# Causal attention on one core: 64-row matmul pairs instead of zero-padded operands, and a new order of the hand-overs between the engines

### Which function is being tuned?

```python
xn = layernorm(x)
q, k, v = xn @ Wq + bq, xn @ Wk + bk, xn @ Wv + bv
e = einsum('qhd,khd->hqk', q, k) / sqrt(64)
e = where(key < query, e, -1e30)
a = softmax(e, over keys) * (query > 0)
out = x + (a @ v) @ Wu + bu
```

### What does the change do?

Only `causal_attention` is changed. Its parts are:

- The zero padding is gone. `xT` and `k` hold two samples or two heads in the lower and upper 64 rows, and each matmul of queries, keys, values and scores becomes a pair that contracts over 64 rows each, one on rows 0 to 63 and one on rows 64 to 127, into two PSUM banks. The heads in `sc` and `pr` are therefore in the order even heads, odd heads (`HEAD_ORDER`).
- Queries and keys of one pair of heads are moved out of PSUM by one engine: VectorE in steps 0 and 2 of a group, ScalarE in steps 1 and 3. The values of two samples are moved by one ScalarE copy every other step.
- The value bias and the output bias are folded into one row that is computed once at the start and added to `h` when the layer norm has read it; the scale of the scores moves into the queries; the factor `later` moves into the normalisation, which drops one small VectorE instruction.
- The exponentials of ScalarE are split, five heads before the copy of the transposed probabilities and three at the end of the step. The copy `uT` moves from ScalarE to VectorE. `outT` has two buffers. The input transposes, the output projection and its transposes sit in other steps of the group than before.

The new lines, with the removed ones left out where the kernel above shows them:

```diff
+HEAD_ORDER = [2 * (c % HPAIRS) + c // HPAIRS for c in range(HEADS)]
...
-        xpad = p.sb("xpad", [P, 2, CG // 2, 2, TOK])
-        q = p.sb("q", [P, 2, HPAIRS, CG, TOK])
-        kpad = p.sb("kpad", [P, 2, HPAIRS, CG, 2, TOK])
+        xT = p.sb("xT", [P, 2, CG // 2, TOK])
+        q = p.sb("q", [P, 2, HPAIRS, 2, CG // 2, TOK])
+        k = p.sb("k", [P, 2, HPAIRS, 2, CG // 2, TOK])
...
+        outT = p.sb("outT", [P, 2, HPAIRS, CG, TOK])
...
+        QK_AHEAD = CG + 2
+        QK_ON_VECTOR = (0, 2)
+        EARLY = 5
...
+        def qk_at(n, slot, b):
+            return (n + 1, 1 - slot, b + 2) if b < 2 else (n + 2, slot, b - 2)
+        def keep_qk(eng, n, slot, b):
+            group, kslot, hp = qk_at(n, slot, b)
+            eng.wait_ge(s.qk_psum, CG * n + b + QK_AHEAD + 1)
+            eng.wait_ge(s.scores, count(CG * (group - 1)))
+            made = PS[:, 0:2, :].rearrange("p b (w x) -> p w b x", w=2)
+            return [(dst[:, kslot, hp].rearrange("p b m t -> p b (m t)"), made[:, w], bqk[:, w, hp:hp + 1])
+                    for w, dst in ((0, q), (1, k))]
...
-                nc.gpsimd.memset(xpad[:], 0.0).then_inc(s.zeroed, 1)
-                nc.gpsimd.memset(kpad[:], 0.0).then_inc(s.zeroed, 1)
...
-                dve.wait_ge(s.zeroed, 2)
+                nc.vector.tensor_scalar(bqk[:, 0, :], bqk[:, 0, :], D ** -0.5, None, ALU.mult).then_inc(s.scaled, 1)
+                dve.wait_ge(s.bvT_psum, 1)
+                nc.vector.tensor_copy(bvT[:].rearrange("p a t -> p (a t)"), PS[:, 0, :]).then_inc(s.bvT, 1)
+                dve.wait_ge(s.const_psum, 1)
+                nc.vector.tensor_copy(bias[:], PS[:, 1, D:2 * D]).then_inc(s.bu_row, 1)
+                dve.wait_ge(s.bu_row, 1)
+                nc.vector.scalar_tensor_tensor(out=bias[:], in0=PS[:, 1, 0:D], scalar=later[:, 0:1], in1=bias[:],
+                                               op0=ALU.mult, op1=ALU.add).then_inc(s.bias, 1)
+                dve.wait_ge(s.bias, 1)
+                dve.wait_ge(s.scaled, 1)
...
                     if there(t):
...
+                        e = b % 2
                         dve.wait_ge(s.exp, t + 1)
...
+                        nc.vector.reciprocal(tot[:, e], tot[:, e]).then_inc(s.recip, 1)
                         dve.wait_ge(s.recip, t + 1)
...
+                        nc.vector.scalar_tensor_tensor(out=pr[:, e], in0=pr[:, e], scalar=later[:, 0:1],
+                                                       in1=spread(tot[:, e], 2, TOK), op0=ALU.mult, op1=ALU.mult)\
                             .then_inc(s.norm, 1)
...
+                    if there(CG * (n + 2)) and b == 2:
...
+                        dve.wait_ge(s.v_psum, count(2 * (n + 1)))
+                        nc.vector.tensor_copy(xT[:, slot].rearrange("p a t -> p (a t)"), PS[:, 7, 0:CG // 2 * TOK])\
+                            .then_inc(s.xT, 1)
+                    if there(CG * (n - 1)) and b == 3:
+                        dve.wait_ge(s.uT_psum, n)
+                        dve.wait_ge(s.u_psum, count(n - 1))
+                        nc.vector.tensor_copy(uT[:].rearrange("p a t -> p (a t)"), PS[:, 7, :]).then_inc(s.uT, 1)
                     if there(t + 2):
+                        e = b % 2
                         dve.wait_ge(s.scores, t + 3)
...
+                        dve.wait_ge(s.exp, count(t + 1))
+                        nc.vector.tensor_tensor(sc[:, e], PS[:, 2:4, :].rearrange("p a (h t) -> p (a h) t", t=TOK),
+                                                spread(mask[:], 1, HEADS), ALU.add).then_inc(s.masked, 1)
                         dve.wait_ge(s.masked, t + 3)
...
+                        nc.vector.tensor_reduce(nmax[:, e], sc[:, e], AX.X, ALU.max, negate=True).then_inc(s.nmax, 1)
+                    if there(t + QK_AHEAD) and b in QK_ON_VECTOR:
+                        for (dst, src, col), scale in zip(keep_qk(dve, n, slot, b), (D ** -0.5, 1.0)):
+                            nc.vector.tensor_scalar(dst, src, scale, col, ALU.mult, ALU.add).then_inc(qk_kept[b], 1)
...
+                    if there(CG * (n + 3)) and b == 1:
...
+                        hf = h[:, bass.ds(CG * (n + 3), CG), :]
+                        nc.vector.tensor_tensor(hf, hf, spread(bias[:], 1, CG), ALU.add).then_inc(s.biased, 1)
...
                     if there(t - 1):
+                        oslot, ob = (slot, b - 1) if b else (1 - slot, CG - 1)
                         act.wait_ge(s.o_psum, t)
...
+                        act.wait_ge(s.uT_psum, count(n - 1 if b else n - 2))
+                        nc.scalar.activation(outT[:, oslot, :, ob, :], PS[:, 6, :].rearrange("p (a t) -> p a t", t=TOK),
                                              ACT.Copy).then_inc(s.outT, 1)
+                    if there(CG * n) and b % 2 == 0:
+                        act.wait_ge(s.v_psum, 2 * n + b // 2 + 1)
+                        nc.scalar.activation(v[:, slot, b:b + 2, :], PS[:, 0:2, :], ACT.Copy).then_inc(v_kept[b // 2], 1)
                     if there(t + 1):
...
                         act.wait_ge(s.nmax, t + 2)
                         act.wait_ge(s.prT_psum, count(t))
...
+                        act.wait_ge(s.norm, count(t))
+                        exponentials(t, b, range(0, EARLY))
                     if there(t):
                         act.wait_ge(s.prT_psum, t + 1)
+                        act.wait_ge(s.o_psum, t)
                         nc.scalar.activation(prT[:], PS[:, 4:6, :].rearrange("p a (h t) -> p (a h) t", t=TOK),
                                              ACT.Copy).then_inc(s.prT, 1)
...
+                    if there(t + QK_AHEAD) and b not in QK_ON_VECTOR:
+                        for (dst, src, col), scale in zip(keep_qk(act, n, slot, b), (D ** -0.5, 1.0)):
+                            nc.scalar.activation(dst, src, ACT.Identity, bias=col, scale=scale).then_inc(qk_kept[b], 1)
+                    if there(t + 1):
+                        exponentials(t, b, range(EARLY, HEADS)).then_inc(s.exp, 1)
...
+                for hp in range(HPAIRS):
+                    mm = nc.tensor.transpose(PS[:, 0, hp * P:(hp + 1) * P], bv[:, hp * P:(hp + 1) * P], ident[:])
+                mm.then_inc(s.bvT_psum, 1)
+                pe.wait_ge(s.bvT, 1)
+                for hp in range(HPAIRS):
+                    nc.tensor.matmul(PS[:, 1, 0:D], bvT[:, hp, :], wu[:, hp, :], start=(hp == 0), stop=(hp == HPAIRS - 1))
+                nc.tensor.matmul(PS[:, 1, D:2 * D], bu[:].broadcast_to([P, P]), ident[:, 0:D], start=True, stop=True)\
+                    .then_inc(s.const_psum, 1)
+                pe.wait_ge(s.bias, 1)
...
                     if there(t + 2):
...
+                        kslot, kb = (slot, b + 2) if b < 2 else (1 - slot, b - 2)
+                        if b == 2:
+                            for which in range(CG):
+                                pe.wait_ge(qk_kept[which], 2 * (n + 2))
                         pe.wait_ge(s.masked, t + 2)
                         for hp in range(HPAIRS):
...
+                            for a in range(2):
+                                rows = slice(64 * a, 64 * a + 64)
+                                mm = nc.tensor.matmul(PS[:, 2 + a, hp * TOK:(hp + 1) * TOK],
+                                                      q[rows, kslot, hp, kb % 2, kb // 2, :],
+                                                      k[rows, kslot, hp, kb % 2, kb // 2, :], start=True, stop=True)
                         mm.then_inc(s.scores, 1)
                     if there(t):
                         pe.wait_ge(s.norm, t + 1)
...
+                    if there(t + QK_AHEAD):
+                        group, kslot, hp = qk_at(n, slot, b)
+                        pe.wait_ge(s.xT, group + 1)
+                        if b % 2 == 0:
+                            pe.wait_ge(v_kept[b // 2], groups(n + 1))
+                            if not there(CG * n):
+                                pe.wait_ge(qk_kept[(b - 1) % CG], 2 * groups(n + 2))
+                        else:
+                            pe.wait_ge(qk_kept[b - 1], 2 * groups(n + 2 if b == 1 else n + 3))
+                        for which in range(2):
+                            for a in range(2):
+                                rows = slice(64 * a, 64 * a + 64)
+                                mm = nc.tensor.matmul(PS[:, a, 256 * which:256 * (which + 1)],
+                                                      wqk[rows, which, hp * P:(hp + 1) * P],
+                                                      xT[rows, kslot].rearrange("p m t -> p (m t)"), start=True, stop=True)
+                        mm.then_inc(s.qk_psum, 1)
+                    if there(CG * (n + 2)) and b == 1:
...
+                    if there(CG * (n - 1)) and b == 2:
...
+                    if there(CG * (n - 1)) and b == 3:
...
                     if there(t):
                         pe.wait_ge(s.prT, t + 1)
...
+                        if b % 2 == 0:
```

(103 more changed lines are left out.)

59 lines of the change are left out of this document (2 added, 57 removed).

### Where does the old version spend its time?

One profiled execution on the slowest core, in us unless ns is written; L12 is line 12 of the kernel. 1 busy time (PEld: TensorE's weight loads), 2 busy tenths in 40 slices (PEclk: granted clock), 3 DMA queues, 4 the chain that ended last, 5 costly groups with the idle time before them and its releaser, 6 DMA issues. The chain is left out here.

```text
span 6182.6 us, 131197 instructions
## 1 busy us (share of the span) xinstructions
PE 5881.6 (95%) x49448; PEld 2494.5 (40%) x49448; DVE 5418.1 (88%) x9486; ACT 5116.0 (83%) x7455; POOL 223.7 (4%) x212
## 2 busy tenths in 40 slices
PE   8979999999999999999999999999998799999978
PEld 4543333333333333333333333333333556666633
DVE  5549999999999999999999999999998588888877
ACT  2229999999999999999999999999997478888844
POOL 0000000000000000000000000000000300000011
PEclk9989999999999999999999999999999999999989
DMA  5311111111111111111111111111111000000000
GB/s 108 66 26 30 34 33 32 32 34 34 32 32 33 32 34 34 32 32 33 33 35 32 32 32 34 33 34 32 32 32 55 0 1 0 0 0 0 1 9 19
DMA packets 194182, 181.48 MB, mean 29 GB/s; under 512 B 43458, under 2 KB 176802, under 8 KB 184226
## 3 DMA queue, kind: packets, MB, share of 16 engines
q1 hardware_dynamic: 193570, 172.92, 11.0%
HBM read 88.93 MB, written 71.30 MB: 26 GB/s over the span
## 5 line engine op out<-in xcount | busy, mean ns | idle before, releaser
L837 ACT ACTIVATE l_tiles<-l_qs,l_nxh 128x1024 f32<-128x1024 f32 x3584 | 3783.2, 1139 | 272.8 <-PE banks L867 240.5
L867 PE MATMUL banks<-l_tiles,l_window 128*32 128x512 f32 x32768 | 3604.7, 594 | 61.9 <-ACT l_tiles L837 44.6
L781 DVE TENSOR_SCALAR l_tiles<-l_qs,l_xT 128x1024 f32<-128x1024 f32 x4608 | 3188.7, 745 | 127.5 <-PE banks L867 118.2
L867 PEld LDWEIGHTS banks<-l_tiles,l_window 128*32 128x32 f32 x32768 | 1017.6, 110 | 2456.4 <-issue 2228.3
L1331 ACT ACTIVATE ca_pr<-ca_sc,ca_nmax 128x128 f32<-128x128 f32 x1024 | 396.0, 389 | 2.3
L1371 PE MATMUL banks<-ca_kpad,ca_q 128*128 128x256 f32 x1024 | 242.1, 379 | 0.6 <-issue 0.6
L99 POOL TENSOR_TENSOR l_ln_rstd<-l_ln_var,l_ln_minus_half 128x2 f32<-128x2 f32 x64 | 81.1, 1267 | 4141.3 <-DVE l_ln_var L734 4141.3
L684 DVE SCALAR_TENSOR_TENSOR banks<-banks,l_xterm,l_terms 128x128 f32<-128x128 f32 x768 | 222.2, 349 | 4.4 <-PE banks L867 4.4
L1371 PEld LDWEIGHTS banks<-ca_kpad,ca_q 128*128 128x128 f32 x1024 | 192.1, 190 | 67.3 <-issue 47.5
L702 DVE TENSOR_TENSOR l_a<-l_a,l_den 128x512 f32<-128x512 f32 x256 | 175.1, 684 | 43.4 <-issue 43.4
L879 PEld LDWEIGHTS banks<-l1w_ident,l_a 128*128 128x128 f32 x1024 | 108.3, 141 | 234.6 <-issue 231.8
(11 more groups left out here) (263 smaller groups left out, 5423.1 us busy)
## 6 DMA issues: line engine op xcount, KB each, us to landing
l_bounce<-l_a SPq DMA_DIRECT2D x1024, 64.0 KB, 2.0
l_eT<-l_bounce SPq DMA_DIRECT2D x256, 256.0 KB, 3.0
tok_taps<-tok_h SPq DMA_DIRECT2D x192, 64.0 KB, 2.0
tok_xin<-in_x_rows_dram SPq DMA_DIRECT2D x32, 255.9 KB, 7.1
tok_xin<-in_x_rows_dram SPq DMA_DIRECT2D x16, 256.0 KB, 6.1
out_dram<-h SPq DMA_DIRECT2D x16, 256.0 KB, 2.6
rtw_wr<-in_rt_wr_dram SPq DMA_DIRECT2D x1, 2064.0 KB
exw_select_f<-in_ex_select_dram SPq DMA_DIRECT2D x1, 1024.0 KB, 6.8
```

The source lines that it names most:

```text
L781: nc.vector.tensor_scalar(tiles[:, m, c, :], qs[:, j, :], xT[:, j, 0, key:key + 1], 0.0, ALU.subtract, ALU.max).then_inc(s.tile_vector, 1)
L837: nc.scalar.activation(tiles[:, m, c, :], qs[:, j, :], ACT.Abs, scale=0.5, bias=nxh[:, j, key:key + 1]).then_inc(s.tile_scalar, 1)
L867: mm = nc.tensor.matmul(PS[32 * c:32 * c + 32, bank % 2, :], window[:, hh, BANK_QUADS - 1 - kq:BANK_QUADS - 1 - kq + 32], tiles[:, m, :, h ...
```

### What were the times without the change?

| What | Value |
|---|---|
| profiled execution, its time | 6184.42 us |
| its span | 6182.6 us |
| busy over the span: TensorE / VectorE / ScalarE | 95% / 88% / 83% |
| steady part of the causal attention, 5000 to 5800 us: same three | 98% / 86 to 87% / 85 to 86% |
| VectorE, 128x1024 mask-and-add and row maximum (L1284, L1289) | 1219 and 1220 ns a sample |
| VectorE, 128x1024 normalisation (L1268), its 128x8 factor (L1266) | 1225 and 231 ns a sample |
| VectorE, value copy (L1280), half of the keys (L1296) | 687 and 743 ns a sample |
| VectorE, the two copies into `xpad` (L1274, L1275) | 409 and 427 ns a group |
| ScalarE, one head's exponentials (L1331), eight a sample | 388 ns |
| ScalarE, transposed probabilities (L1336) | 1012 ns a sample |
| ScalarE, transposed output (L1324), `uT` (L1352) | 597 ns a sample, 687 ns a group |
| idle of VectorE and of ScalarE at the start, until GpSimd's zeros in `kpad` were written (L1248) | 10.4 and 13.1 us |

### What happened to the run time?

Faster: a run takes 2.5% less time than it did.

The changed kernel took 6039.86 us in the median (6037.93 to 6046.49), against 6196.47 us before: a ratio of 0.975, with a 95% interval of 0.9733 to 0.9767, or 156.6 us less. The profiled execution took 6046.49 us, its span 6044.8 us.

The account below looks back on a forecast made before the run. TensorE bounds causal attention; with pairs ScalarE would, at 5.78 us of work plus 0.4 of waits, so 6.2 instead of 7.19 us a sample. Over 128 samples: 6196 - 127 = 6069, rounded to 6070 us (6035 to 6115, 8 cases in 10).

Parts of the forecast that it names:

- TensorE bounds the kernel before: Steady causal attention: TensorE 98% busy, VectorE and ScalarE about 86% and 85%, in 7.19 us a sample.
- Four half-height matmuls cost what two full ones do: Scores, queries, keys and values: 64-row pairs run side by side, so TensorE falls about 2.5 to 4.6 us a sample.
- ScalarE then sets the pace, with 5.78 us of work and 0.4 us of waits: Steady causal attention after the change: ScalarE bounds the stage, at 6.2 us a sample instead of 7.19.
- The wait of 0.84 us for half of the keys goes: Key copies in causal attention: the 0.84 us wait for the other half of the keys disappears.
- The loop from the probabilities through VectorE and TensorE back to ScalarE is barely covered by five exponentials, and could close: Hand-over in each step: five exponentials barely cover it; 0.4 us of waits added; closed, ScalarE waits 1.6 us.
- the slower time that the prediction feared: Closed loop of normalisation, transposes and copy: 7.38 us a sample, kernel about 6220 us; chance 0.04 for slower by over 0.2%.
- The constants at the start cost about what the dropped zeroing gives back: Start of the stage: the folded bias's constants and the dropped zeroing about cancel; no size in us given.

### Why was the prediction right, and where a term was off?

The prediction said: TensorE bounds the stage, half-height pairs take that bound away, then ScalarE sets the pace at about 6.2 us a sample instead of 7.19, and the kernel takes 6070 us (6035 to 6115). It took 6039.86 us.

The main cause: TensorE, 98% busy in a step of 7.19 us (one sample), was what held the step, and the pairs took it from 7.07 to 5.37 us of busy time a sample. When every pair was kept from overlapping in the changed kernel, it took 6281.8 us, more than before, with TensorE 100% busy. But the pairs only open the way. With the scores paired alone in the old kernel the time fell by 43 us; with queries and keys paired too, which there needed more waits, it did not fall. The step follows TensorE down as far as it does because the change also orders the hand-overs and takes 0.5 to 0.6 us a sample each off ScalarE and VectorE: with the exponentials in one block again the changed kernel took 6142.9 us, with a copy put back on ScalarE (0.52 us a sample) 6090.7, with an addition put back on VectorE (0.60 us) 6068.2. Each of these is the price of undoing one part while the others stand, so they need not add up to the gain. The second buffer of `outT`, the folded biases and the new places of the transposes were not undone one by one, and what each gives is not shown.

Point by point:

- *TensorE bounds the kernel before.* Right: with the scores paired alone, and no added wait, its busy time fell by about 0.5 us a sample and the step by 0.33.
- *Four half-height matmuls cost what two full ones do.* Right as a mechanism: eight records of queries and keys took 1.13 us paired and 1.99 us unpaired. The size was off: the prediction halved recorded durations and forecast 2.5 us less TensorE time a sample; the busy time fell by 1.7, to 5.37 us instead of 4.6. A recorded duration overlaps the next matmul's start, as in these rows of the kernel before:

```profile
5213.86 1.02 PE L1392 MATMUL banks<-ca_xpad,caw_wqk 128*128 128x512 f32 x2
...
5214.72 1.02 PE L1395 MATMUL banks<-ca_xpad,caw_wqk 128*128 128x512 f32 x2
...
5215.58 0.60 PE L1410 MATMUL banks<-caw_ident,ca_uT 128*128 128x128 f32 x4
...
5217.13 1.12 PE L1426 MATMUL banks<-caw_wv,ca_xpad 128*128 128x512 f32 x2
...
5218.09 1.89 PE L1371 MATMUL banks<-ca_kpad,ca_q 128*128 128x256 f32 x8
...
5219.82 1.04 PE L1380 MATMUL banks<-caw_ident,ca_pr 128*128 128x128 f32 x8
```

From start to start the scores, the queries and keys, and one sample's values took 1.73, 1.72 and 0.96 us before, and 1.09, 1.07 and 0.48 us after: 4.41 against 2.64 us, 1.77 us less. That the miss of 0.8 us did not show in the time is partly luck: 5.37 us is below ScalarE's 5.62 us, but by 0.25 us only. When only the scores lost part of their overlap (0.55 us), TensorE was 97% busy and the kernel about 20 us slower.
- *ScalarE then sets the pace, with 5.78 us of work and 0.4 us of waits.* This is the term that was mis-sized. ScalarE worked 5.62 us and waited 0.35 us, 5.97 us in all, which makes 156 us of gain instead of 127. The copies that it gained were priced at recorded durations, 1.00 us for the values of two samples and 0.67 us for queries or keys, but a copy's record overlaps the start of the next: from start to start they took 0.90 and 0.57 us, which is 0.05 + 0.10 us less a sample, nearly all of the 0.16 us. That ScalarE is first in line is borne out in part by the added work (0.35 of 0.52 us reach the time), but VectorE holds the step too (0.18 of 0.60), which the prediction did not say; it was busy for 5.55 us where the prediction had about 5.4.
- *The wait of 0.84 us for half of the keys goes.* It went, but it was worth nothing by itself. Taken out of the old kernel with paired scores, it changed 6151.3 to 6150.1 us: the same idle time came back as waits for TensorE.
- *The loop from the probabilities through VectorE and TensorE back to ScalarE is barely covered by five exponentials, and could close.* Barely covered is right: in 92 samples of the changed kernel ScalarE waited 13 times for the transposes, for 2.5 us in all. But this loop closed in no run, so the slower time that the prediction feared is not shown. Another loop, which the prediction did not name, can close: with all eight exponentials ahead of the copy of the transposed probabilities, ScalarE no longer waits for the transposes, but the copy comes later, TensorE waits for it before the output matmuls, and ScalarE waits for the output before its next exponentials. That cost 0.68 us a step.
- *The constants at the start cost about what the dropped zeroing gives back.* About right: the layer norm of the first group began 8.0 us after the stage's first instruction before, 4.6 us after it now, which is 3.3 us of the 156.6.

The Trainium skill, page "TensorEngine Tiling (Array Packing)", section "PSUM Bottleneck", says that tiling speeds up TensorE but not the evacuation of PSUM, and that after a fourfold speedup the copies out of PSUM may become the bottleneck. The trace goes that way already with pairs: after the change ScalarE and VectorE, which move everything out of PSUM here, are 94% and 93% busy, TensorE 90%. But it is not the copies alone: eight exponentials of 0.39 us a sample, which read no PSUM, are over half of ScalarE's 5.62 us.

### What carries over to other kernels?

Where three engines are 98%, 86% and 85% busy, relief for the first alone may be worth little (here 43 us for the scores, and nothing where the pairs also brought waits): cut work on the others and loosen the order in the same change, and test each part by undoing it in the finished kernel, not only by adding it to the old one. A wait shown in the trace is not yet a price: two waits that were pushed out of a full step came back elsewhere. Sum an engine's work from the distance between starts, not from recorded durations.

### What did the runs show of the hardware?

- Matmuls on different rows overlapped without being neighbours. With two matmuls of rows 0 to 63 issued ahead of two of rows 64 to 127, eight records of 64x256 took 1.14 us, as in alternating order (from their start to the next matmul's 1.07 us in both orders), against 1.99 us when all used the same rows. With four ahead of four (64x128) the overlap was only partial: 1.71 us, against 1.16 and 2.05. The Trainium skill, page "TensorE: Matmul & The Clock Gate", section "The mechanism", says that matmuls start and end strictly in program order. That would leave one overlapping pair in the first case, three rounds of four, or about 1.5 us as an estimate from the 1.99; the measured 1.14 us differs, and decides here.
- In the run without any overlap, TensorE was granted a clock of 0.50, its level of 1.2 GHz, in each 10 us from 4950 to 5080 us, although it was 100% busy from 5000 us on, and 1.00 (2.4 GHz) from 5090 us on; between 4900 and 5000 us, partly in the stage before, it was 76% busy at a mean of 0.70. Three groups took 41.6 to 52.3 us there instead of 29.9. The changed kernel had 1.00 from 4990 us on.
